# Second node pass of a four-layer graph network: steps of 1024 nodes instead of 512

### What is the reference?

```python
# layer 2, for every node (readout is a segment sum made before)
prompts = jax.nn.relu(readout @ W1 + b1) @ W2 + b2
x = _layernorm(x + (x + prompts))
# layer 3, for a node without edges: aggregated = 0
update_input = jnp.concatenate([node_state, aggregated, global_nodes], axis=-1)
delta = _mlp(update_input, upd_w1, upd_b1, upd_w2, upd_b2)
x = node_state + delta
out = (x - mu) * jax.lax.rsqrt(var + LN_EPS) * ln_gamma + ln_beta
x = _layernorm(node_state + out)
```

### What was edited?

`pass_nodes_b` takes 1024 nodes (eight tiles) per step, so it has 98 steps instead of 196, with up to 13 steps between load and store. A PSUM bank holds 512 columns, so the turned rows and the two hidden layers go through their one bank in two halves inside a step, with new semaphores raised by 2 after the first half and by 5 after both; prompts and deltas have two banks each. The small operations on the norms run once per step on 24 columns, from SBUF; before, some of their operands lay in PSUM, and a copy of the statistics to SBUF came first. Of eight tiles DVE now scales six and POOL two; before, two and two of four. ACT takes the tiles of the results in three lots among its copies. In its DMA program stores are issued ahead of loads.

```diff
+            W = 2 * K
+            new = Rings(0, RING)
+            read, x2, y2, x3, x3b, y4, y5, res = (new.wide(4) for _ in range(8))
+            h3 = new.wide(2)
+            readt, act1, x3t, scaled_n, at_dst = (new.wide(1)[0] for _ in range(5))
+            dst_rows = [at_dst[:, i * 2 * P:(i + 1) * 2 * P] for i in range(4)]
+            ON_POOL = 2
+            ON_DVE = W - ON_POOL
+            n4 = sb("nb_scaled_by_rstd", [P, ON_POOL * P])
...
+            gathered = Tally(pair("nb_gathered"), 2)
+            b_readt, b_act1, b_x3t, b_u, b_prompt, b_delta = (bank[0], bank[1], bank[2], bank[3], bank[4:6], bank[6:8])
+            C = 3 * W
+            n_stats = sb("nb_stats", [P, C, 6])
...
                 @block.sync
                 def _(sp):
-                    sp_program(sp, step_done, "nb", NODE_GROUPS,
-                               [(0, read, load_rows(readout)), (3, x2, load_rows(tables[1]))],
-                               [(6, x3, load_rows(tables[2])), (15, res, load_rows(out)),
-                                (2, tiles(dst_rows), place_dst_rows)], STEPS, *RANGE)
+                    sp_program(sp, step_done, "nb", WIDE_GROUPS,
+                               [(0, read, load_wide(readout)), (2, x2, load_wide(tables[1]))],
+                               [(5, x3, load_wide(tables[2])), (13, res, load_wide(out)),
+                                (2, dst_rows, place_dst_rows)], STEPS, *RANGE, stores_first=True)
 
...
-                        if on(8):
-                            pool.tensor_tensor(x3b[(u - 8) % 4], x3[(u - 8) % 4], wide["beta"][:], ALU.add)
-                        if not isinstance(t, int) or t < NODE_GROUPS:
-                            pool.tensor_copy(index_now[0][:, u:u + 1], dst_index[:, bass.ds(t, 1)]).then_inc(indexed, 1)
+                        if on(7):
+                            pool.tensor_tensor(half(x3b[(u - 7) % 4], 0), half(x3[(u - 7) % 4], 0), wide["beta"][:],
+                                               ALU.add)
+                        live = not isinstance(t, int) or t < WIDE_GROUPS
+                        if live:
+                            pool.tensor_copy(index_now[u % 2][:, 0:2],
+                                             dst_index[:, bass.ds(t * 2, 2)]).then_inc(indexed, 1)
                             copies[0] += 1
...
-                        if on(11):
-                            for k in range(HALF, K):
-                                last = pool.tensor_scalar(tiles(n4)[k], tiles(y4[(u - 11) % 4])[k],
-                                                          rstd[(u - 1) % 2][:, K + k:K + k + 1], zero_col[:], ALU.mult,
-                                                          ALU.add)
+                        if on(9):
+                            for k in range(ON_DVE, W):
+                                last = pool.tensor_scalar(n4[:, (k - ON_DVE) * P:(k - ON_DVE + 1) * P],
+                                                          tiles_of(y4[(u - 9) % 4])[k],
+                                                          n_rstd[(u - 1) % 2][:, W + k:W + k + 1], zero_col[:],
+                                                          ALU.mult, ALU.add)
                             last.then_inc(normed, ALL)
                         else:
                             pool.sem_inc(normed, ALL)
-                        if not isinstance(t, int) or t < NODE_GROUPS:
+                        if live:
                             pool.wait_ge(indexed, copies[0] + copies[1])
                             pool.sem_inc(pool_checked, 1)
-                            pool.indirect_dma_start(
-                                out=tiles(dst_rows)[u], out_offset=None, in_=readout,
-                                in_offset=bass.IndirectOffsetOnAxis(ap=index_now[0][:, u:u + 1],
-                                                                    axis=0)).then_inc(gathered.add(u % 2), 16)
-                        if on(11):
+                            for k in range(2):
+                                pool.indirect_dma_start(
+                                    out=dst_rows[u][:, k * P:(k + 1) * P], out_offset=None, in_=readout,
+                                    in_offset=bass.IndirectOffsetOnAxis(ap=index_now[u % 2][:, k:k + 1],
+                                                                        axis=0)).then_inc(gathered.add(u % 2), 16)
+                        if on(7):
+                            pool.tensor_tensor(half(x3b[(u - 7) % 4], 1), half(x3[(u - 7) % 4], 1), wide["beta"][:],
+                                               ALU.add)
+                        if on(9):
                             pool.wait_ge(normed, due + ALL)
-                            pool.tensor_tensor(scaled_n[:, HALF * P:], n4[:, HALF * P:], wide["gamma"][:, HALF * P:],
+                            pool.tensor_tensor(scaled_n[:, ON_DVE * P:], n4[:], wide["gamma"][:, 0:ON_POOL * P],
                                                ALU.mult).then_inc(scaled, ALL)
                         else:
                             pool.sem_inc(scaled, ALL)
...
-                        if on(11):
+                        if on(9):
                             pool.wait_ge(half_scaled, due + ALL)
                             pool.wait_ge(scaled, due + ALL)
 
-                            pool.tensor_tensor(y5[(u - 11) % 4], scaled_n, x3b[(u - 11) % 4],
+                            pool.tensor_tensor(y5[(u - 9) % 4], scaled_n, x3b[(u - 9) % 4],
                                                ALU.add).then_inc(step_done, 1)
...
 
                     def body(t, u, on):
                         await_step(act, t, step_done)
-                        if on(0):
-                            act.wait_ge(readt_out, t + ALL)
-                            act.activation(readt[u % 2], b_readt[:], ACT.Copy)
-                        if on(6):
-                            act.wait_ge(x3t_out, t + ALL)
-                            act.activation(x3t[u % 2], b_x3t[:], ACT.Copy)
+
+                        def x3_tiles(i):
+                            if on(4):
+                                for k in range(i * K, i * K + K):
+                                    act.activation(tiles_of(x3[(u - 4) % 4])[k], tiles_of(y2[(u - 4) % 4])[k], ACT.Copy,
+                                                   scale=n_rstd[(u - 1) % 2][:, k:k + 1])
+
+                        def result_tiles(first, end):
+                            if on(12):
+                                for k in range(first, end):
+                                    c = 2 * W + k
+                                    act.activation(tiles_of(res[(u - 12) % 4])[k], tiles_of(y5[(u - 12) % 4])[k],
+                                                   ACT.Identity, bias=n_shift[:, k:k + 1],
+                                                   scale=n_rstd[(u - 1) % 2][:, c:c + 1])
+
+                        def copy_turned(i):
+                            if on(0):
+                                act.wait_ge(readt_out, raised(t, i))
+                                act.activation(half(readt, i), b_readt[:], ACT.Copy).then_inc(readt_copied, PART[i])
+                            else:
+                                act.sem_inc(readt_copied, PART[i])
+                            if on(5):
+                                act.wait_ge(x3t_out, raised(t, i))
+                                act.activation(half(x3t, i), b_x3t[:], ACT.Copy).then_inc(x3t_copied, PART[i])
+                            else:
+                                act.sem_inc(x3t_copied, PART[i])
+
+                        def prompt_hidden(i):
+                            if on(0):
+                                act.wait_ge(act1_out, raised(t, i))
+                                act.activation(half(act1, i)[0:H, :], b_act1[0:H, :], ACT.Relu,
+                                               bias=col["b1"][:]).then_inc(act1_copied, PART[i])
+                            else:
+                                act.sem_inc(act1_copied, PART[i])
+
+                        def update_hidden(i):
+                            if on(5):
+                                act.wait_ge(u_out, raised(t, i))
+                                act.activation(half(h3[u % 2], i), b_u[:], ACT.Relu,
+                                               bias=col["upd_c_node"][:]).then_inc(h3_copied, PART[i])
+                            else:
+                                act.sem_inc(h3_copied, PART[i])
+
+                        copy_turned(0)
+                        x3_tiles(0)
+                        prompt_hidden(0)
                         act.wait_ge(var_ready, t + ALL)
-                        act.activation(root[:], var[0][:], ACT.Sqrt).then_inc(root_ready, ALL)
-                        if on(5):
-                            act.wait_ge(x3_read, t + ALL)
-                            for k in range(K):
```

(243 more changed lines are left out.)

### Where does the old version spend its time?

The page is one execution under the profiler, slowest core; times in us unless marked ns, Lnnn a source line. Parts: engine busy times, 40 slices in busy tenths (PEclk is TensorE's granted clock), DMA queues, the critical chain, the costliest instruction groups (busy, mean ns, idle before and its releaser), DMA issues. The chain is left out here.

```text
span 4333.1 us, 79842 instructions
## 1 busy us (share of the span) xinstructions
PE 3153.8 (73%) x17271; PEld 2171.0 (50%) x17271; DVE 3257.4 (75%) x13837; ACT 2581.3 (60%) x6287; POOL 2946.2 (68%) x3350
## 2 busy tenths in 40 slices
PE   3777777666376556648878588888888886788883
PEld 2777777444222124326666455555555554444442
DVE  6999999677433377757666389999989998587777
ACT  2999999433144324432222178888888887555553
POOL 3555555387777427755666578888888887577775
PEclk9999999888699879878888799999999998899986
DMA  4888887688477568844555355665555553554441
GB/s 147 295 292 290 292 293 277 226 271 262 157 250 244 167 198 257 255 147 104 106 105 100 63 185 196 198 200 200 198 190 200 198 196 131 171 146 139 139 131 41
DMA packets 577619, 829.25 MB, mean 191 GB/s; under 512 B 97371, under 2 KB 300425, under 8 KB 577494
## 3 DMA queue, kind: packets, MB, share of 16 engines
q1 hardware_dynamic: 499094, 716.87, 50.0%
q0 software_dynamic: 78400, 111.04, 10.5%
HBM read 445.33 MB, written 386.98 MB: 192 GB/s over the span
## 5 line engine op out<-in xcount | busy, mean ns | idle before, releaser
L580 PE MATMUL bank<-ident,arena 128*128 128x128 f32 (+1 forms) x4508 | 703.8, 301 | 817.4 <-POOLq L719 282.7
L580 PEld LDWEIGHTS bank<-ident,arena 128*128 128x128 f32 (+1 forms) x4508 | 538.0, 151 | 1103.3 <-POOLq L719 302.2
L684 POOL DMA_INDIRECT arena<-state,index_now x392 | 415.0, 1059 | 195.6 <-issue 108.1
L876 ACT ACTIVATE arena<-arena,na_shift,na_rstd 128x128 f32<-128x128 f32 x1274 | 510.2, 480 | 22.5 <-POOLq L854 12.0
L698 POOL DMA_INDIRECT state<-arena,put_now x392 | 408.2, 1041 | 151.5 <-issue 100.9
L1167 DVE BATCH_NORM_STATS2 bank<-arena 128x6 f32<-128x128 f32 x2352 | 501.7, 281 | 0.0
L849 POOL DMA_INDIRECT arena<-in_x_dram,index_now x392 | 372.4, 950 | 174.7 <-issue 94.7
L707 POOL DMA_INDIRECT readout<-arena,add_now x196 | 317.3, 1619 | 217.2 <-issue 102.5
L1140 ACT ACTIVATE arena<-arena,shift,rstd 128x128 f32<-128x128 f32 x784 | 321.3, 485 | 0.0
L915 DVE BATCH_NORM_STATS2 na_stats<-arena 128x6 f32<-128x128 f32 x1568 | 320.7, 277 | 0.0
L1056 POOL TENSOR_TENSOR arena<-arena,n_beta 128x512 f32<-128x512 f32 x196 | 250.1, 1276 | 83.3 <-DVE rstd L1216 68.1
(11 more groups left out here) (317 smaller groups left out, 8267.6 us busy)
## 6 DMA issues: line engine op xcount, KB each, us to landing
state<-arena SPq DMA_DIRECT2D x196, 512.0 KB
readout<-zeros SPq DMA_DIRECT2D x198, 256.0 KB, 5.2
arena<-in_x_dram SPq DMA_DIRECT2D x98, 512.0 KB, 4.9
arena<-readout SPq DMA_DIRECT2D x196, 256.0 KB
arena<-state SPq DMA_DIRECT2D x196, 256.0 KB
state<-arena SPq DMA_DIRECT2D x196, 256.0 KB, 3.0
out_dram<-arena SPq DMA_DIRECT2D x196, 256.0 KB, 3.0
arena<-goes_on SPq DMA_DIRECT2D x147, 256.0 KB, 3.8
```

The source lines that it names most:

```text
L580: last = pe.transpose(to[0:width, k * P:(k + 1) * P], of[:, k * width:(k + 1) * width], ident[:])
L684: pool.indirect_dma_start(out=ring[(u + 2) % 4][:, k * P:(k + 1) * P], out_offset=None, in_=table, in_offset=bass.IndirectOffsetOnAxis(ap= ...
L876: return act.activation(tiles_of(to)[k], tiles_of(of)[k], ACT.Identity, bias=shifts[(u - 1) % 2][:, c:c + 1], scale=n_rstd[(u - 1) % 2][:, ...
```

### How long did it take before?

| what | value |
|---|---|
| median of 3 runs | 4331.44 us (4326.73 to 4332.08) |
| profiled execution, its own time | 4334.87 us |
| span of its profile | 4333.1 us |
| busy in the span: PE, DVE, ACT, POOL | 3153.8, 3257.4, 2581.3, 2946.2 us |
| busy in 2800 to 3000 us, inside the second node pass: PE, DVE, ACT, POOL | 172.78, 184.44, 170.74, 177.01 us |
| DMA in 2800 to 3000 us | 60% busy, 197 GB/s |

### Faster or slower?

Slower: a run takes 2.0% more time than it did.

With steps of 1024 nodes the kernel took 4420.99 us (median of 4 runs, 4404.69 to 4429.28), against 4331.76 us before: a ratio of 1.0203 with a 95% interval of 1.0173 to 1.0234, so 2% or 89 us slower, an interval well clear of no change. The profiled execution took 4404.69 us, its span 4402.9 us. The pass, from ACT's first square root in it to the first one of the pass behind it (2463.3 to 3689.9 us before, 2459.3 to 3763.5 after), went from 1226.6 to 1304.2 us; these 78 us are more than the 70 us by which the two profiles differ in span, so the loss lies in this pass.

What follows compares the result with a forecast made beforehand. DVE and ACT together bound the old step; ACT was to set the new one at about 10.9 us. Saving 94 us in the steady part, less 40 for filling and emptying, gains 54: 4277 us, between 4238 and 4312.

Steps and rivals of the forecast that it cites:

- DVE's 1024 nodes at 10.2 us: In the pass, DVE's work per 1024 nodes was to fall from 11.86 us to an estimated 10.2 us.
- ACT sets the step, at 10.9 us: In the pass, ACT's two chains of 5.07 us plus one 0.86 us wait were to set the step, about 10.9 us.
- Saving in the steady part, 94 us: In the pass, 98 steps falling from 11.86 to 10.9 us were to save 94 us.
- Filling and emptying cost 40 us more: At the pass's ends, thirteen lags of longer steps were to cost some 108 us instead of 68, giving back 40 us.
- POOL near 9 us, PE near 8 us: In a step of the pass, POOL, with half its scaling gone, was to end near 9 us, PE near 8.
- The way to the other side: Waits between halves on ACT's chain: 12.1 us steps lose 24 us, filling 52 more, about 4407 us; chance of slower 0.09.

### Why was the prediction wrong?

**The main cause.** The changed kernel is slower because norm operations on DVE now read both of their inputs from SBUF and wait while POOL adds or multiplies rows in SBUF. Before, the reciprocals, gaps and the gamma row lay in a PSUM bank of their own; the change needs that bank, since prompts now have two. In three of four successive steps of the changed kernel's trace the product of variances and reciprocals took 1.43 to 1.45 us instead of 0.18, beside POOL's add over 1024 columns; in the other one, where that add was already over, the same product from SBUF took 0.18 us, so SBUF alone does not cost it, but six scaled tiles lost 2.2 us to two shorter operations of POOL. Moving that one product behind eight statistics, with nothing else changed, took the kernel from 4420.99 to 4300.16 us, 0.8% (0.5 to 1.1) faster than before the change; moving four operands of the old kernel from PSUM to SBUF made that one 317 us slower (4650.53 us, one run).

The Trainium skill, "SBUF — State Buffer", section "Who interferes with whom", says that a DVE instruction with two SBUF inputs contends with a GpSimd instruction that reads SBUF; the page's section "Summary: rules for kernel authors" adds that the second of the two to issue blocks until the first is done. The trace agrees: the product started at 3009.30 us, behind the start of POOL's add at 3008.36, and ended 0.04 us behind it, at 3010.75 and 3010.71 us. "Who interferes with whom" also says that an instruction with at most one SBUF input, outside the two-port modes, does not contend; the statistics, with one input, took 275 ns on average in the changed kernel, more than half of them beside POOL's adds and multiplication, and 281 ns before.

**Step by step.**

- *DVE's 1024 nodes at 10.2 us*: this is the step that failed. It priced the operations by the durations they had with an operand in PSUM, and took the move to SBUF, which the diff shows, for free. In the changed kernel DVE's step was 11.86 us where only the product waited. With the product moved, DVE worked from 3001.50 to 3011.93 us, 10.4 us: the sum was 0.2 us low for operations that wait for nobody.
- *ACT sets the step, at 10.9 us*: not in the changed kernel, where in four successive steps DVE ended three and ACT the fourth, in which PE's clock had fallen. With the product moved ACT did set nearly every step, at 11.28 us; of the 0.4 us more, 0.26 is a wait for PE's hidden layer of the update in the first half.
- *Saving in the steady part, 94 us*: in 800 us of the pass POOL's 570 instructions, nine to a step, make 63.3 steps of 12.63 us; before, ACT's 1739, thirteen to a step, make 133.8 steps, or 11.96 us per 1024 nodes. That is a loss of 98 x 0.67 = 66 us. With the product moved the step of 11.28 us gains 98 x 0.68 = 67 us.
- *Filling and emptying cost 40 us more*: what is left of the changed kernel's 1304.2 us behind 98 x 12.63 is 66 us, against 1226.6 - 196 x 5.98 = 55 before: 11 us more. Steady part and filling give 77 of the 78 us that the pass grew by. That the steps were unlike blurs this sum, since the first full ones took 11.85 us. With the product moved, where nearly all took 11.28 us, 1191.6 - 98 x 11.28 leaves 86 us, 31 more than before: not far from the forecast, and the reason why a gain of 67 us in the steady part made that kernel only 32 us faster than the one before the change.
- *POOL near 9 us, PE near 8 us*: POOL ended 9.4 us into a step, as forecast, but its room in time said nothing of DVE, which it kept waiting with its add of 2.35 us. PE ended at about 10 us: it was busy for 10.09 us of the step, where the same work had taken about 10.3 us in two steps before. So 8 us was too low for the work itself; that cost nothing while DVE took longer.
- *The way to the other side, a step of 12.1 us and 4407 us by waits of ACT for PE between the two halves that share a bank*: the time came close to that by luck, as the reason did not hold. ACT's wait inside a normal step was 0.26 us, and with the halves untouched, moving the product alone took the kernel to 4300 us.

**The follow-on.** By the timeline, DVE as the last engine of a step also started late behind each jump of the loop, 0.39 us after its last operation, which let POOL's second beta add (the one that follows its gathers) meet the last of the six tiles; the longer step left PE idle for 2.68 us, and the step behind it ran with a granted clock of 0.77 and took 14.53 us. With the product moved the clock was 1.00 over 800 us and none of this was seen; holding back POOL's second beta add alone, which frees the tiles and leaves the product waiting, gave 4380.15 us. That the idle time brings the low clock is not shown as the whole cause: in that run the clock still fell in three of 50 steps, behind idle times of 1.75 to 1.77 us.

### What carries over to other kernels?

When an operand moves from PSUM to SBUF, count the SBUF inputs of every VectorE instruction that reads it, and lay those with two beside what GpSimd does at that moment; that GpSimd was busy for only 545 of 800 us said nothing of it. Such a wait shows in the profile as a long instruction, not as idle time: look for a small operation whose mean is out of line with its neighbours of the same size, and for the instruction of the other engine that ends with it. Here the cure was the order: one product behind eight statistics with one input each, worth 121 us.

### What was not expected of the hardware?

- A waiting VectorE instruction did not get in between two GpSimd instructions that follow each other. One scaled tile of 0.35 us took 2.52 us, across two operations of POOL of 1.28 and 0.73 us. By its record it had started at 3029.54 us, 0.40 us before the first of them, so start times alone do not tell which engine will wait. The view of that line of the changed kernel between 3025 and 3045 us gives the shortest, median and longest in ns:

```profile
L1243 DVE SCALAR_TENSOR_TENSOR arena<-arena,nb_rstd,n_gamma x12: 346/346/2521, 3028.2 to 3042.3; 128x128 f32<-128x128 f32 x12
```

The timeline has the long one by itself:

```profile
3029.54 2.52 DVE L1243 SCALAR_TENSOR_TENSOR arena<-arena,nb_rstd,n_gamma 128x128 f32<-128x128 f32 x1
```

- A small operation waits out what is left of the add: a product of 24 columns took 1.45 us beside an add of 2.35 us, eight times its own 0.18 us.
- TensorE's granted clock fell to its lower level, 1.2 GHz, behind all 14 idle times of about 2.7 us between 2600 and 3400 us of the changed kernel. Idle times of 1.76 us mostly left it at 1.00, but with POOL's second beta add held back it fell behind three of these as well, at 2816, 3045 and 3154 us. What decides there stays open.
